# The query projection in fp32 without a split, and a new order of the opening on all engines

## The diff under test

The query projection takes x and wq as they were loaded: four fp32 products (two per group of 128 columns) in place of twelve fp32r ones; the rounding of x and wq (ScalarE) and their rests (VectorE) are gone, and with them the buffers x_hi, x_lo, wq_hi, wq_lo. Every item has an xT buffer of its own, so no load of xT waits. The warming products before the key projection are 6 and not 3, and 2 of the same kind follow it (idle_turns). The first product of maxima stands right behind the first query projection; the look's turn, the second query projection and the first value projection follow it, and the second product of maxima stands behind the branch and the first turn. The first reduction of maxima and the rest of the keys stand ahead of the branch on VectorE, and the look's reduction moves behind the first q_mask copy. One of the four mask copies of item 0 goes from ScalarE to VectorE; on GpSimd the first spread_lo stands before the mask copies.

```diff
-    WARM = 3
+    WARM = 6
+    FILL = 2
...
         beta_sb = sb("beta_sb", [P, D])
 
         x_in = [sb(f"x_in{b}", [P, QT, D]) for b in range(B)]
-        xT = [sb(f"xT{n}", [P, DT, S]) for n in range(XT_BUFS)]
-        x_hi = [sb(f"x_hi{n}", [P, DT, S], F32R) for n in range(2)]
-        x_lo = [sb(f"x_lo{n}", [P, DT, S], F32R) for n in range(2)]
+        xT = [sb(f"xT{b}", [P, DT, S]) for b in range(B)]
         cT = sb("cT", [P, GROUPS, PIECES, DT, PB * BK])
         m_look = sb("m_look", [P, (GROUPS - 1) * BK * B * S // P], U8)
         m_in = sb("m_in", [P, GROUPS, B, S], U8)
...
             return projected(blocks).index((n, p)) + 1
 
         def value_bank(n, p):
-            return p_q if (n, p) == (0, PIECES - 1) else p_v
+            return p_q if (n, p) == (0, PIECES - 1) else p_w[0]
 
 
         OUT_AT = [(3, 0, 0), (4, 0, 1), (5, 1, 0), (6, 1, 1), (7, 2, 0), (7, 2, 1)]
...
                                  mask_t[n].rearrange("c (b q) -> c b q", b=B)).then_inc(s_mask[n], 16)
 
             def load_xT(b):
-                if b >= XT_BUFS:
-                    sp.wait_ge(s_x_lo, b - XT_BUFS + 1)
-                sp.dma_start(xT[b % XT_BUFS][:, :, :], x_t[b]).then_inc(s_xT[b], 16)
+                sp.dma_start(xT[b][:, :, :], x_t[b]).then_inc(s_xT[b], 16)
 
             load_ctx(0, 0)
             sp.dma_start(wk_sb[:, :, :], wk).then_inc(s_wk, 16)
             load_xT(0)
-            sp.dma_start(wq_in[:, :, :], wq).then_inc(s_wq, 16)
+            sp.dma_start(wq_sb[:, :, :], wq).then_inc(s_wq, 16)
             load_mask(0)
             sp.dma_start(m_look[:, :], mask_t[1:GROUPS].rearrange("g c r -> (g c r)")
                          .rearrange("(p f) -> p f", p=P)).then_inc(s_look_in, 16)
...
             pool.wait_ge(s_kT_hi, 1)
             spread(k_hi[1][HALF[1], 0, :, :, :], kT_hi[0], HALF[1], 0).then_inc(s_k_first_too, 1)
             pool.wait_ge(s_k_first_too, 1)
+            spread_lo(0, 1)
             mask_rows(0)
-            spread_lo(0, 1)
             mask_rows(1)
             spread_hi(1, 1)
             spread_lo(1, 1)
...
             def mask_rows(b):
 
                 act.wait_ge(s_mask[0], 32)
-                for half in range(2):
+                for half in range(2 if b else 1):
                     r = HALF[1 - half]
                     last = act.activation(q_mask[half][r, b, :, :],
                                           m_in[r, 0, b, :].unsqueeze(1).to_broadcast([BK, NG, S]), ACT.Copy, scale=-BIG)
                 last.then_inc(s_mask_rows, 1)
-
-            def round_x(b):
-                act.wait_ge(s_xT[b], 16)
-                if b >= 2:
-                    act.wait_ge(s_q_proj, b - 1)
-                act.activation(x_hi[b % 2][:, :, :], xT[b % XT_BUFS][:, :, :], ACT.Copy).then_inc(s_x_hi, 1)
 
             def round_k(blocks, n, p):
                 i = count(blocks, n, p)
...
                             value_bank(n, p)[HALF[b % PB], 0:D].rearrange("p (j h d) -> p j h d", h=2, d=HD)[:, :, half, :], ACT.Copy)
                 last.then_inc(s_v_copied, 1)
 
-            round_x(0)
-            act.wait_ge(s_wq, 16)
-            act.activation(wq_hi[:, :, :], wq_in[:, :, :], ACT.Copy).then_inc(s_wq_hi, 1)
             round_k(1, 0, 0)
             mask_rows(0)
-            round_x(1)
             round_q(0)
-            round_x(2)
-            copy_v(1, 0, 0)
             for half in range(2):
                 copy_q(0, half)
 
...
                     act.activation(y[m][:, t, :], z_of(b, t), ACT.Identity, bias=shift[m][:, t:t + 1],
                                    scale=rstd[m][:, t:t + 1]).then_inc(s_normal, 1)
 
+                if blocks > 1:
+                    copy_v(blocks, 0, 0)
                 for n, p in projected(blocks)[1:-1]:
                     round_k(blocks, n, p)
                     copy_v(blocks, n, p)
+
                 def normalise_of(u):
                     for at, b, t in OUT_AT:
                         if at == u:
                             normalise(b, t)
 
                 copy_max(0)
-                round_x(3)
+                if blocks == 1:
+                    copy_v(blocks, 0, 0)
                 for u in range(UNITS):
                     if u == UNITS - 1:
                         normalise_of(u - 1)
...
             last.then_inc(s_beside[1], 1)
             dve.memset(q_lo[1][HALF[0], :, :, :].bitcast(F32), 0.0).then_inc(s_q_lo_zero[1], 1)
 
-            def rest_x(b):
-                dve.wait_ge(s_x_hi, b + 1)
-                if b >= 2:
-                    dve.wait_ge(s_q_proj, b - 1)
-                dve.tensor_tensor(x_lo[b % 2][:, :, :], xT[b % XT_BUFS][:, :, :], x_hi[b % 2][:, :, :].bitcast(F32),
-                                  ALU.subtract).then_inc(s_x_lo, 1)
-
             def rest_k(blocks, n, p):
                 i = count(blocks, n, p)
                 dve.wait_ge(s_kT_hi, i)
...
                                              q_mask[half][r, b, :, :].bitcast(F32), ALU.subtract)
                 last.then_inc(s_q_lo, 1)
 
-            rest_x(0)
-            dve.wait_ge(s_wq_hi, 1)
-            dve.tensor_tensor(wq_lo[:, :, :], wq_in[:, :, :], wq_hi[:, :, :].bitcast(F32),
-                              ALU.subtract).then_inc(s_wq_lo, 1)
-
-            dve.wait_ge(s_look_in, 16)
-            dve.tensor_reduce(least_row[:, :], m_look[:, :].bitcast(U16), AX.X, ALU.min).then_inc(s_look, 1)
+            def first_max(u):
+
+                dve.wait_ge(s_max_mm[u % 2], 1)
+                dve.tensor_reduce(row_max[u % 2][:, 0, :], sc[u % 2][:, :, :].rearrange("p h (r c) -> p (h r) c", c=BK),
+                                  AX.X, ALU.max).then_inc(s_max_red, 1)
 
             r = HALF[0]
             dve.wait_ge(s_const, N_HEAD_ROWS)
...
                               head_rows[r, :].unsqueeze(1).unsqueeze(3).to_broadcast([BK, NG, HH, BK]),
                               ALU.mult).then_inc(s_k_first, 1)
 
+            rest_k(1, 0, 0)
+
+            dve.wait_ge(s_mask[0], 32)
+            dve.tensor_scalar(q_mask[1][r, 0, :, :], m_in[r, 0, 0, :].unsqueeze(1).to_broadcast([BK, NG, S]),
+                              -BIG, None, ALU.mult).then_inc(s_mask_first, 1)
             r = HALF[1]
             dve.wait_ge(s_q_proj, 1)
             dve.tensor_copy(q_mask[1][r, 0, :, :], p_queries[0][r, :].rearrange("p (g s) -> p g s", g=NG)).then_inc(s_q_mask_too, 1)
+            dve.wait_ge(s_look_in, 16)
+            dve.tensor_reduce(least_row[:, :], m_look[:, :].bitcast(U16), AX.X, ALU.min).then_inc(s_look, 1)
+            first_max(0)
             dve.wait_ge(s_look_turned, 1)
-            dve.tensor_reduce(least_all[:, :], p_w[0][0:1, 0:P], AX.X, ALU.min).then_inc(s_look, 1)
+            dve.tensor_reduce(least_all[:, :], p_w[1][0:1, 0:P], AX.X, ALU.min).then_inc(s_look, 1)
             dve.wait_ge(s_look, 2)
             dve.tensor_scalar(one_block[:, :], least_all[:, :], TRUE_PAIR, None, ALU.is_ge).then_inc(s_one_block, 1)
-            rest_k(1, 0, 0)
 
             def rest(blocks):
                 def maxima(u):
 
-                    for kb in range(blocks):
+                    for kb in range(0 if u else 1, blocks):
                         dve.wait_ge(s_max_mm[u % 2], u // 2 * blocks + kb + 1)
                         dve.tensor_reduce(row_max[u % 2][:, kb, :],
                                           sc[u % 2][:, :, :].rearrange("p h (r c) -> p (h r) c", c=BK), AX.X,
...
                 for n, p in projected(blocks)[1:-1]:
                     rest_k(blocks, n, p)
                 maxima(0)
-                rest_x(1)
                 rest_q(0)
                 for u in range(UNITS):
                     if u + 1 < UNITS:
                         maxima(u + 1)
                     if u == 0:
-                        for n in Q_AT.values():
-                            rest_x(n)
                         rest_q(1)
                         rest_k(blocks, 0, 1)
                     if u == 1:
...
         def _(pe):
 
             pe.wait_ge(s_zero, 1)
-            for _ in range(WARM):
-                pe.matmul(sc[1][:, 1, 0:2 * P], neg_max[0][:, 0, :, :], neg_max[0][:, :, :, :], start=True, stop=True)
+
+            def idle_turns(n):
+
+                for _ in range(n):
+                    pe.matmul(sc[1][:, 1, 0:2 * P], neg_max[0][:, 0, :, :], neg_max[0][:, :, :, :], start=True, stop=True)
+
+            idle_turns(WARM)
 
             def project_k(blocks, n, p):
                 i = count(blocks, n, p)
...
                     last = pe.matmul(value_bank(n, p)[:, 0:D], cT[:, n, p, t, :], wv_sb[:, t, :], start=(t == 0), stop=(t == DT - 1))
                 last.then_inc(s_v_proj, 1)
 
-            def project_q(b, blocks=1):
-
-                if b == 1:
-                    pe.wait_ge(s_v_copied, len(projected(blocks)) - 1)
-                elif b:
+            def project_q(b):
+
+                if b >= 2:
                     pe.wait_ge(s_q_lo, b - 1)
```

(43 more changed lines are left out.)

## The program it belongs to

```python
qs = (q @ wq) ; ks = (k @ wk) ; vs = (v @ wv)          # q = x, k = v = ctx, split into 16 heads of 16
scores = einsum(qs, ks) / sqrt(16)
scores = where(mask, -inf, scores)                     # mask is True for the first 192 to 256 keys
attn = softmax(scores) @ vs
out = attn @ wo + q
out = (out - mean) / sqrt(var + 1e-5) * gamma + beta
```

## Where the time went without the edit

| | |
|---|---|
| time, median of 3 runs | 67.62 us (67.11 to 68.13) |
| the profiled execution: its time / span of its slowest core | 67.8 us / 65.8 us (core 1) |
| spans of the 8 cores | 64.2 to 65.8 us |
| mean granted TensorE clock | 0.965 to 0.979 on six cores, 0.926 and 0.925 on the slowest two (65.8 and 65.4 us) |
| busy, share of the span | PE 78%, PEld 62%, DVE 79%, ACT 67%, POOL 57% |
| chain that ended last | PE 42%, DVE 27%, DMA 9%, issue 6%, ACT 5% |
| granted clock of core 1 in windows of 2 us | 1.00 to 8 us, 0.56, 0.50, 0.50 and 0.73 up to 16 us, 1.00 from there to 58 us |
| granted clock of core 0, the same windows | 1.00 throughout to 58 us (span 64.2 us) |
| query projection at full clock (core 1, from 16.70 us) | three rounds of 4 fp32r products, the second and third started 0.48 us after the one before |
| output projection at full clock (core 1, from 40.44 us) | 0.86 us for two fp32 products of 256 columns |
| the look's reduction, L628 | 0.95 us |
| DMA engines | 0.73 to 1.1 busy from 4 to 16 us on these cores, near idle after |

### Profiler output for the unedited kernel

The page is one execution under the profiler, slowest core; times in us unless marked ns, Lnnn a source line. Parts: engine busy times, 40 slices in busy tenths (PEclk is TensorE's granted clock), DMA queues, the critical chain, the costliest instruction groups (busy, mean ns, idle before and its releaser), DMA issues.

```text
span 65.8 us, 1263 instructions; the slowest of 8 cores (64.2 to 65.8 us)
## 1 busy us (share of the span) xinstructions
PE 51.5 (78%) x387; PEld 40.7 (62%) x387; DVE 52.0 (79%) x111; ACT 44.1 (67%) x92; POOL 37.6 (57%) x58
## 2 busy tenths in 40 slices
PE   2950659998996999996899799999999999960000
PEld 2710559797995689595469579498695885640000
DVE  3679097729999999999999969969799598988400
ACT  5980396578479499999499999996966792320000
POOL 4788339569999404994001999157183498757000
PEclk9999955559999999999999999999999999999965
DMA  0877999899940000000000000000200102213320
GB/s 0 189 97 247 304 321 280 262 304 294 77 56 0 10 0 0 0 0 0 5 5 0 0 10 0 0 5 0 80 0 30 60 0 80 80 55 106 105 80 12
DMA packets 3772, 5.19 MB, mean 79 GB/s; under 512 B 432, under 2 KB 2224, under 8 KB 3760
## 3 DMA queue, kind: packets, MB, share of 16 engines
q1 hardware_dynamic: 3760, 5.05, 29.2%
HBM read 4.00 MB, written 1.05 MB: 77 GB/s over the span
## 4 chain that ended last, share of the span: by engine, by line
PE 42%; DVE 27%; DMA 9%; issue 6%; ACT 5%; SPq 2%; POOL 1%; DVEq 0%; POOLq 0%; ACTq 0%
PE sc L911 10%; PE p_w L937 9%; DMA wq_in<-wq 9%; DVE row_max L652 7%; DVE q_lo L618 6%; PE sc L842 5%; PE p_q L813 4%; DVE x_lo L600 4%; PE p_v L953 4%; PE p_q L953 3%; PE p_v L797 3%; DVE q_max L748 2%; DVE neg_max L664 2%; PE sc L878 2%; ACT probs L519 2%
## 5 line engine op out<-in xcount | busy, mean ns | idle before, releaser
L320 POOL TENSOR_TENSOR k_hi<-kT_hi,head_rows 64x512 fp32r<-64x512 f32 x7 | 7.7, 1105 | 11.5 <-PE sc L911 9.1
L652 DVE TENSOR_REDUCE row_max<-sc 128x16 f32<-128x1024 f32 x8 | 9.8, 1224 | 2.7 <-PE sc L842 2.6
L320 POOL TENSOR_TENSOR k_lo<-kT_lo,head_rows 64x512 fp32r<-64x512 f32 x8 | 8.9, 1117 | 1.6 <-DVE kT_lo L610 1.1
L519 ACT ACTIVATE probs<-sc 128x512 f32<-128x512 f32 x16 | 9.1, 594 | 0.8 <-PE sc L911 0.5
L509 ACT ACTIVATE q_max<-sc 64x256 fp32r<-64x256 f32 x16 | 6.1, 379 | 3.5 <-PE sc L878 3.4
L842 PEld LDWEIGHTS sc<-k_hi,q_mask 128*128 128x128 f32 x32 | 5.1, 223 | 2.8 <-issue 2.6
L911 PE MATMUL sc<-q_mask,k_hi 128*128 128x256 f32 x32 | 6.7, 292 | 0.0
L842 PE MATMUL sc<-k_hi,q_mask 128*128 128x256 f32 x32 | 6.5, 339 | 0.1
L366 POOL TENSOR_TENSOR rstd<-var_eps,neg_half 128x1 f32<-128x1 f32 x6 | 3.3, 551 | 5.8 <-DVE var_eps L702 5.6
L911 PE MATMUL sc<-q_max,k_lo 128*128 128x256 f32 x32 | 6.4, 283 | 0.0
L911 PE MATMUL sc<-q_lo,k_hi 128*128 128x256 f32 x32 | 6.4, 283 | 0.0
(11 more groups left out here) (98 smaller groups left out, 132.9 us busy)
## 6 DMA issues: line engine op xcount, KB each, us to landing
xT<-x_t SPq DMA_DIRECT2D x4, 256.0 KB, 5.9
x_in<-x SPq DMA_DIRECT2D x4, 256.0 KB, 6.3
out<-y SPq DMA_DIRECT2D x8, 128.0 KB, 2.0
cT<-ctx_t SPq DMA_DIRECT2D x2, 128.0 KB, 4.5
wk_sb<-wk SPq DMA_DIRECT2D x1, 256.0 KB, 5.4
wq_in<-wq SPq DMA_DIRECT2D x1, 256.0 KB, 6.1
wv_sb<-wv SPq DMA_DIRECT2D x1, 256.0 KB, 6.4
wo_sb<-wo SPq DMA_DIRECT2D x1, 256.0 KB, 7.1
```

Of the source, the lines that this page charges most:

```text
L320: return pool.tensor_tensor(to, kT[r, :, b % PB, :].bitcast(F32).unsqueeze(2).to_broadcast([r.stop - r.start, NG, HH, BK]), head_rows[r, : ...
L519: last = act.activation(probs[u % 2][:, half * 2:half * 2 + 2, :], sc[u % 2][:, half, :].rearrange("p (c s) -> p c s", c=2), ACT.Exp, scal ...
L652: dve.tensor_reduce(row_max[u % 2][:, kb, :], sc[u % 2][:, :, :].rearrange("p h (r c) -> p (h r) c", c=BK), AX.X, ALU.max).then_inc(s_max_ ...
```

## On the chip

Run time went down by 3.1%.

The kernel takes 65.17 us (median of 4 runs, 64.88 to 65.45), beside 67.38 us for the kernel before in the same comparison: a ratio of 0.9685, interval 0.9607 to 0.9763, or 2.2 us less. In a second comparison it came to 65.40 beside 67.25 us, a ratio of 0.973 (0.963 to 0.983). In the profiled execution the spans of the cores are 62.3 to 63.5 us, against 64.2 to 65.8 before.

A forecast was written before the change was run, and what follows sets the result against it. No engine alone bounds the opening, but a chain from wq's arrival to q_lo; afterwards mostly TensorE. With q_lo(1) 2 to 2.5 us earlier and 0.28 us paid for each of two later projections, net about 2 us: 65.6 us (64.5 to 67.0).

The forecast's parts named there:

- The passes leave the chain: Opening: wq's rounding (0.64 us) and the subtractions of x(1) (0.68), x(2) and x(3) (2.13) go; q_lo(1) 2 to 2.5 us earlier.
- An fp32 projection costs 1.72 us at full rate: TensorE's query projection: about 1.72 us against 1.44 for fp32r at full clock, about 3.4 against 2.93 at half.
- each later one then costs TensorE 0.28 us more: After q_lo(1): TensorE pays 0.28 us for each of the two later query projections in fp32.
- Who ran at half rate, and why: Opening: slowest core at half clock from about 8.2 to 14.8 us after TensorE's 2.57 us standstill; core 0 kept full clock.
- Three more warming products close the gap before wk: TensorE ahead of wk: they fill the standstill, so full clock throughout and q(0) done at about 10.4 us instead of 11.9.
- neg_max(0) 1.5 us earlier: First maxima on VectorE: neg_max(0) comes some 1.5 us earlier, after the look's reduction eats part of the gain.
- The look's reduction: VectorE, opening: this 0.95 us reduction stands before the first maxima's and eats part of the gain.
- The way to the other side: Opening: filling fails to hold the clock, fp32 products run at half, first maxima over 1 us later; kernel takes 68.2 us.

## Review

### Why the prediction was right, and where its steps were not

The prediction was 65.6 us (64.5 to 67.0), faster; the kernel takes 65.17 us. The main cause of the 2.2 us is the query split that is gone from VectorE and ScalarE: the kernel before with the fp32 projection alone took 65.96 us beside 67.68, 1.7 us less. The second part is TensorE's rate in the opening: with three more warming products and two filling ones alone the kernel took 66.67 us, 1.0 less. The two overlap a little: both edits together, with the order of the work as it was, took 65.30 us, 2.4 less. That is 1.4 for the split with the warming in place, and 0.7 for the warming with the split gone. Of the split's part, in the medians of the eight cores, 0.3 us are there by the first negated maxima (neg_max(0)), 1.1 by the end of q_lo(1), the rest of the second item's queries, and 1.5 at VectorE's last instruction; which of the passes gave how much was not tested one by one.

- **The passes leave the chain.** Forecast: wq's rounding (0.64 us) and the subtractions of x(1) (0.68) and of x(2) and x(3) (2.13) lie on the chain, and q_lo(1) comes 2 to 2.5 us earlier. Held: on the slowest cores q_lo(1) ended at 21.7 instead of 24.0 us, and in the medians 1.7 us earlier (2.2 in the second comparison). Not all of the removed 3.45 us came back as time: the fp32 projections of 1.73 us each are on the chain now, where TensorE takes over from VectorE.
- **An fp32 projection costs 1.72 us at full rate.** Held: 1.73 in the chain, 1.89 with its tail. At half rate it costs more than the 3.4 us forecast: 3.79 in the chain of the slowest core with the fp32 projection alone. That each later one then costs TensorE 0.28 us more than the fp32r rounds missed for x(2): before, its third round waited 0.62 us for the subtraction on core 1, so it took 2.45 us from first start to end (19.66 to 22.11), and takes 1.9 now. For x(3) it holds: three rounds 0.48 us apart before (from 25.28 us), 1.7 us now.
- **Who ran at half rate, and why.** Forecast: only the slowest cores were at half, since they stood still before wk came, while core 0 kept the full clock. This step failed, though its conclusion (full rate throughout, q(0) done at 10.4) held: q(0) was done at 10.48 on core 7. The rounds' spacing of 0.85 us against 0.48 shows that seven of eight cores were at half rate in the first query projection before, five of them under a recorded clock of 1.00; and core 0, at full rate in the query projection, had done its key projection at half (1.83 us for eight instructions). Nor is the idle time before wk the mark of a core that drops: core 6 stood still 0.45 us before its key projection, did it at full rate (1.13 us), then stood still for 3.30 us waiting for wq's rounding, and was at 0.50 from 8 us; core 1 itself did its key projection at full rate (1.13 us) right after the 2.57 us. What marks the cores that fall back stays open. (Core 1's stretch at 0.50 lasted to 15.0 us, not 14.8.)
- **Three more warming products close the gap before wk.** They close it and go on: on the slowest core after, wk had landed at 5.4 us and the key projection began behind the warming at 6.53; wq had landed at 7.8 and the query projection began behind the filling at 8.59. The warming, the key projection and k_hi are that core's chain, so part of what the full rate gives is paid back to the warming. With wq landed at 7.2 us on both, a core of the changed kernel began its query projection at 8.38 and ended VectorE's work at 58.7 us; one without the long warming that came to full rate all the same, at 7.20 and 57.5 us. The forecast had no term for it. A warming of four or five products, or one without the filling, was not tried.
- **neg_max(0) 1.5 us earlier.** Too much: 15.97 to 15.00 us between the slowest cores, and 0.6 in the median (1.1 in the second comparison), while q(0) did come 1.4 us earlier. The way from q(0) to neg_max(0) grew from 4.07 to 4.52 us between these cores. The look's reduction (0.95 us) was in the sum; that the branch stays on this way was not. Before, VectorE came from the flag that the engines branch on (written by 13.12 us) to the first reduction (14.71) in 1.59 us on core 1, where the product of maxima at half rate came last, and in 1.02 us on cores where the branch did; now the 1.02 us stand between the flag and neg_max(0), on every core of both traces. VectorE's k_hi took 1.56 us and not 0.67, but that cost little: the q_mask copy behind it waits for q(0) as well, and the way is 4.35 or 4.36 us on the cores where q(0) came last and 4.50 to 4.52 on the others, 0.15 us.
- **Two misses that cancel.** neg_max(0) gained 0.5 us less than forecast, and yet q_lo(1) came 2.3 us earlier, within the forecast 2 to 2.5, because the way between them shrank by 1.3 us and not by the 0.5 to 1.0 that the forecast left for it. That the total fits so well is in part luck.
- **The new order.** Of the new order the forecast priced only the look's reduction; it gave the rest no number. The kernel before with both other edits reached 0.965 of the time before, the changed one 0.9685 and 0.973: no gain is measured. Its first reduction starts earlier (12.2 and 11.7 us in the medians, against 13.0 with both other edits in the old order), but the branch, 1.02 us in either order, then stands between it and neg_max(0), which starts at 14.8 and 14.3 us against 14.3.
- **The way to the other side.** Forecast: if the filling doesn't hold the clock, 68.2 us. The changed kernel with 3 warming products and no filling, which leaves out more than the filling, shows the mechanism: in one execution a core with full rate in both query projections spanned 61.9 us and one at half rate 66.4, 3.4 of these 4.5 us by the rate and 1.1 by a later wq; its ten times had a median of 67.55 us. With 6 warming products and 2 filling ones all eight cores did the first query projection at full rate, in both traces (1.89 to 1.99 us).

The Trainium skill, GPSIMD Engine Reference, Specifications, says that GpSimd's SBUF interfaces are shared with VectorE, with contention for VectorE's instructions that have two SBUF inputs. The trace agrees: k_hi has two, and takes 1.56 us on the seven cores after where GpSimd began its own k_hi 0.02 or 0.03 us before it, but 0.67 us on core 1 before, where it began at 10.43 us, after most of GpSimd's (9.28 to 10.55). On core 1 after, VectorE began first, and there GpSimd's was the slow one. VectorE, then GpSimd on that core, and the same two on core 7:

```profile
7.04 0.68 DVE L609 TENSOR_TENSOR k_hi<-kT_hi,head_rows 64x512 fp32r<-64x512 f32 x1 [0.33 <-ACT kT_hi L449]
...
7.12 1.51 POOL L313 TENSOR_TENSOR k_hi<-kT_hi,head_rows 64x512 fp32r<-64x512 f32 x1
```

```profile
8.42 1.56 DVE L609 TENSOR_TENSOR k_hi<-kT_hi,head_rows 64x512 fp32r<-64x512 f32 x1 [1.71 <-ACT kT_hi L449]
...
8.40 1.04 POOL L313 TENSOR_TENSOR k_hi<-kT_hi,head_rows 64x512 fp32r<-64x512 f32 x1 [1.25 <-ACT kT_hi L449]
```

So of two such passes that overlap, the one that begins second is the long one. The subtractions that were removed had it too: on core 1 before, x(1)'s took 0.68 us beside a pass of GpSimd with one input, those of x(2) and x(3) 2.13 us together beside one with two (19.59 to 22.15 us). No run moved one of the passes alone; this rests on cores of the same execution.

### What to carry to other kernels

Where several engines share an opening, price a removed pass by what takes over the chain: 3.45 us of VectorE and ScalarE work was worth 1.4 to 1.7 us, because TensorE's fp32 projections (1.73 us each) took over the chain. Read TensorE's rate from the spacing of equal products and not from the granted clock alone, and keep it busy from the first instruction until the first real product, but no longer: three more warming products and two filling ones were worth 0.7 to 1.0 us here, though they held the key projection back by about 1 us on the slowest core; without them cores of one execution lay 4.5 us apart (61.9 and 66.4 us). Test a new order apart from the edits that come with it; this one brought nothing.

### What the runs showed of the hardware that was not expected

- The granted clock read 1.00 on cores whose products ran at half rate: on core 7 before, four fp32r products of 256 columns took 0.85 us from start to start at a recorded 1.00, and on core 1 the same at 0.50. The rate differs from core to core in one execution: without the long warming, core 3 did the first fp32 projection in 1.99 us, core 4 in 3.78.
- A VectorE product of two SBUF inputs (64x512) went from 0.67 to 1.56 us when it started 0.02 us after GpSimd's product of the same form, while GpSimd's took 1.04 us. On core 1, where VectorE started 0.08 us before GpSimd, it was 0.68 and 1.51.
- A branch on a value from memory left VectorE 1.02 us without work (13.97 to 15.00 us on core 7 after) between writing the value and the next instruction, the same on all eight cores in both traces of the changed kernel.
